# Spreads of the tower as four matmuls of 32 rows in column groups, and one order of steps for each body

## The edit

Each matmul of 128 rows in a spread becomes four matmuls of 32 rows, each into its own column group of the array. The lists by engine and the merged order are gone; every body has one list that all engines follow, and packing is two further chains (2 and 3) in that list. The whole body behind the loop takes the loop's list. SyncE also waits for the packing at the end of a body.

```diff
-def first_half(lane, tail, pack):
+def first_half(lane, tail):
...
-    rest = qkv[4:]
-    if pack:
-        for k in range(PACKS):
-            rest.insert(2 * k + 1, ("pack", lane, k))
-    return steps + rest
+    return steps + qkv[4:]
...
-def merged(one, two):
...
 TURNS = {
-    "PE": 
...
-    "ACT": 
...
-    "DVE": 
...
-    "POOL": "011000000000000001111110011100011111111111100011111110000000001101",
+    "loop": 
+        "1100011020100210210101211201001101010110110100101011010101101201010100110100201001012010101000011010"
+        "10101000010101100103131303001011010100101010111101001010301100101111113010101101310103101000",
+    "first": 
+        "2200202002000000002100200002100100100013031010001010010000100000101000000130300310100010101000001011"
+        "01010110003010013100300101010000",
+    "last": "111111011111111111111111111111111111111111101110111011111111",
 }
-def in_turns(chains, steps, turns):
-
-    left = [[step for step in reversed(chain) if step[0] in steps] for chain in chains]
+def in_turns(chains, turns):
+
+    left = [list(reversed(chain)) for chain in chains]
     order = [left[int(t)].pop() for t in turns]
...
-                ahead = max([k + 1 for k, step in enumerate(chains[0]) if step[0] == "pack"] or [0]) if plan[1] == (0,) else 0
-                order = chains[0][:ahead] + merged(chains[0][ahead:], chains[1])
-                def take(engine, steps):
-                    walk(in_turns(chains, steps, turns[engine]) if turns else order, steps)
+                chains += [[("pack", L, k) for k in range(PACKS)] if 0 in plan[L] else [] for L in range(2)]
+                order = in_turns(chains, turns)
+
+                order = [step for step in order if step[0] != "pack" or pair_next[1 - step[1]] is not None]
...
+                        packed_pairs = sum(0 in plan[1 - k] and pair_next[k] is not None for k in range(2))
+                        if packed_pairs:
+                            sp.wait_ge(pack_done, PACKS * packed_pairs)
...
                             for c in range(4):
-                                one = (lane.rs[:, c:c + 1].to_broadcast([C, D]) if groups == 1 else
-                                       lane.shared[0:C, c * D:(c + 1) * D])
-                                mm = pe.matmul(ps[:, bank_b, chunk(c)], one, ident[0:C, 0:C], start=True, stop=True)
+                                for q in range(4):
+                                    one = (lane.rs[:, c:c + 1].to_broadcast([C, 32]) if groups == 1 else
+                                           lane.shared[0:C, c * D + 32 * q:c * D + 32 * q + 32])
+                                    mm = pe.matmul(ps[32 * q:32 * q + 32, bank_b, chunk(c)], one, ident[0:C, 0:C],
+                                                   start=True, stop=True, tile_position=(0, 32 * q))
...
                                 for c in range(4):
-                                    mm = pe.matmul(ps[:, lane.bank + 2 + four, chunk(c)], big["unsum"][:, c * D:(c + 1) * D],
-                                                   lane.rec[:, :], start=True, stop=True)
+                                    for q in range(4):
+                                        mm = pe.matmul(ps[32 * q:32 * q + 32, lane.bank + 2 + four, chunk(c)],
+                                                       big["unsum"][:, c * D + 32 * q:c * D + 32 * q + 32], lane.rec[:, :],
+                                                       start=True, stop=True, tile_position=(0, 32 * q))
...
-                        take("PE", {"norm": norm, "embed": embed, "qkv": qkv, "maxima": maxima, "heads": heads, "proj": proj,
+                        walk(order, {"norm": norm, "embed": embed, "qkv": qkv, "maxima": maxima, "heads": heads, "proj": proj,
...
-            body(((0, 1), (0,)), (None, None), (2, 1), 1)
+            body(TURNS["first"], ((0, 1), (0,)), (None, None), (2, 1), 1)
             with nc.Fori(0, PAIRS // 2 - 2) as i:
-                body(both, (2 * i, 2 * i + 1), (2 * i + 4, 2 * i + 3), i + 2, TURNS)
-            body(both, (PAIRS - 4, PAIRS - 3), (None, PAIRS - 1))
-            body(((), (1,)), (PAIRS - 2, PAIRS - 1), (None, None))
+                body(TURNS["loop"], both, (2 * i, 2 * i + 1), (2 * i + 4, 2 * i + 3), i + 2)
+            body(TURNS["loop"], both, (PAIRS - 4, PAIRS - 3), (None, PAIRS - 1))
+            body(TURNS["last"], ((), (1,)), (PAIRS - 2, PAIRS - 1), (None, None))
```

More of the change, by code:

```diff
@@ L108, in just_tail @@
     return [("tail", lane, part) for part in range(4)]
[L111 to L118, removed]
-def merged(one, two):
[L123 to L131, removed]
-TURNS = {
-    "PE":
-        "0110100010101001101110100110101101010101010101011010100110101100101010010110011100001010110101011011"
-        "001100011011001011010101001010100101001101001000100101111011101010101000",
-    "ACT":
-        "1000011110010100001111111010100011100011101111000111000000011111100000111010100001101110001111000000"
-        "0010011110001100000011111000111111",
-    "DVE":
-        "0110100010101001101110100000111111011111100000011011000110101100100110010110011100001110011010101110"
-        "1111110000001101110000110100101010000000011111100010001111101101010101010000",
-    "POOL": "011000000000000001111110011100011111111111100011111110000000001101",
-}
-def in_turns(chains, steps, turns):
-    left = [[step for step in reversed(chain) if step[0] in steps] for chain in chains]
+TURNS = {
+    "loop":
[5 more added lines that the diff above has]
+    "last": "111111011111111111111111111111111111111111101110111011111111",
+}
+def in_turns(chains, turns):
+    left = [list(reversed(chain)) for chain in chains]
     order = [left[int(t)].pop() for t in turns]
-    assert not left[0] and not left[1]
+    assert not any(left)
     return order
@@ L491, in tower, with body @@
             nc.all_engine_barrier()
-            def body(plan, tails, pair_next, blank_next=None, turns=None):
+            def body(turns, plan, tails, pair_next, blank_next=None):
                 def occ(L, i):
@@ L510, in body @@
                     for half in plan[L]:
-                        chain += (first_half(L, tails[L] is not None, pair_next[1 - L] is not None),
+                        chain += (first_half(L, tails[L] is not None),
                                   second_half(L))[half]
@@ L515, in body @@
                     chains.append(chain)
-                ahead = max([k + 1 for k, step in enumerate(chains[0]) if step[0] == "pack"] or [0]) if plan[1] == (0,) else 0
-                order = chains[0][:ahead] + merged(chains[0][ahead:], chains[1])
-                def take(engine, steps):
-                    walk(in_turns(chains, steps, turns[engine]) if turns else order, steps)
-                packs = [k for k, step in enumerate(order) if step[:2] == ("pack", 0)]
-                assert not packs or ("embed", 1) not in order or packs[-1] < order.index(("embed", 1))
+                chains += [[("pack", L, k) for k in range(PACKS)] if 0 in plan[L] else [] for L in range(2)]
+                order = in_turns(chains, turns)
+                order = [step for step in order if step[0] != "pack" or pair_next[1 - step[1]] is not None]
                 def norm_io(L, n):
@@ L887, in tail @@
                                 pick_tanh(act, pick, t)
-                        take("ACT", {"norm": norm, "qkv": qkv, "heads": heads, "ff": ff, "ret_in": ret_in, "ret_qk": ret_qk,
+                        walk(order, {"norm": norm, "qkv": qkv, "heads": heads, "ff": ff, "ret_in": ret_in, "ret_qk": ret_qk,
                                      "tail": tail})
@@ L1086, in tail @@
                                 pick_slots(dve, pick, t, lane.bank)
-                        take("DVE", {"norm": norm, "embed": embed, "qkv": qkv, "maxima": maxima, "heads": heads, "proj": proj,
+                        walk(order, {"norm": norm, "embed": embed, "qkv": qkv, "maxima": maxima, "heads": heads, "proj": proj,
                                      "ff": ff, "ret_in": ret_in, "ret_qk": ret_qk, "ret": ret, "ret_out": ret_out,
@@ L1124, in tail @@
                                 pick_scatter(pool, pick, t, 0, xn_row, scattered)
-                        take("POOL", {"norm": norm, "pack": pack, "tail": tail})
+                        walk(order, {"norm": norm, "pack": pack, "tail": tail})
                         turns = sum(t is not None for t in tails)
```

## The computation

```python
def rmsnorm(x, w):                               # 197 tokens x 128 channels of each image
    norm = rsqrt(mean(x * x, axis=-1, keepdims=True) + EPS)
    return x * norm * w

def block(x, ln1w, wqkv, wo, ln2w, wg, wu, wd):  # 8 heads of 16
    q, k, v = split(rmsnorm(x, ln1w) @ wqkv.T)
    attn = softmax(einsum('bthd,bshd->bhts', q, k) * scale)
    x = x + einsum('bhts,bshd->bthd', attn, v) @ wo.T
    h2 = rmsnorm(x, ln2w)
    return x + silu(h2 @ wg.T) * (h2 @ wu.T) @ wd.T

x = patch_embed(images)                          # 16 x 16 patches, 3 colours
x = block(block(x, ...), ...)
h = rmsnorm(x, ln_f)
h = h + retention(layernorm(h))                  # k has a group norm over 8 groups
```

## The kernel as it stood

| | before |
|---|---|
| median of three runs | 5625.8 us |
| the profiled execution | 5624.18 us, span 5622.4 us |
| mean granted TensorE clock | 0.807 |
| TensorE matmuls (PE) busy | 4603.0 us, 82% |
| TensorE weight loads (PEld) busy | 3109.0 us, 55% |
| VectorE (DVE) busy | 3124.7 us, 56% |
| ScalarE (ACT) busy | 1592.9 us, 28% |
| GpSimd (POOL) busy | 1868.9 us, 33% |

### One profiled run, no edit

How to read it: one execution, slowest core, us unless ns; L and a number is a source line. 1 busy time by engine, 2 the same in 40 slices (tenths; PEclk the granted TensorE clock), 3 DMA queues, 4 the chain that set the end, 5 groups by cost and what they waited for, 6 DMA issues and landing times. The chain is left out here.

```text
span 5622.4 us, 80653 instructions
## 1 busy us (share of the span) xinstructions
PE 4603.0 (82%) x29712; PEld 3109.0 (55%) x29712; DVE 3124.7 (56%) x8850; ACT 1592.9 (28%) x3262; POOL 1868.9 (33%) x1952
## 2 busy tenths in 40 slices
PE   4788988889898888988889898877779958786891
PEld 2455555555555455555555555554469946665781
DVE  2455545545555555555555554544334479996776
ACT  1222322223222222222223222221135522222440
POOL 1123222222222222222222322221145548777671
PEclk8778889777787878789797777876689979888995
DMA  7033140422404032240422304010035532211566
GB/s 179 8 83 78 22 89 7 89 52 48 90 7 89 11 85 56 44 89 7 89 38 61 85 13 89 7 23 7 5 123 169 167 107 80 71 45 42 180 199 212
DMA packets 248093, 413.74 MB, mean 74 GB/s; under 512 B 39852, under 2 KB 147262, under 8 KB 247678
## 3 DMA queue, kind: packets, MB, share of 16 engines
q1 hardware_dynamic: 193054, 337.64, 24.6%
q0 software_dynamic: 39168, 56.80, 3.2%
q10 hardware_dynamic: 15456, 13.76, 0.7%
HBM read 216.74 MB, written 191.24 MB: 73 GB/s over the span
## 5 line engine op out<-in xcount | busy, mean ns | idle before, releaser
L805 ACT ACTIVATE shared<-ps 99x396 f32<-99x396 f32 (+1 forms) x1472 | 664.9, 499 | 1275.5 <-PE ps L646 623.6
L1099 POOL TENSOR_TENSOR rs<-eps,neg_half 99x4 f32<-99x4 f32 (+1 forms) x224 | 374.8, 1673 | 1707.9 <-DVE eps L902 1707.8
L1256 POOL DMA_INDIRECT done_rows<-m_o,m_to_row x456 | 443.2, 972 | 288.5 <-DVE m_o L1425 167.1
L962 DVE TENSOR_REDUCE mp<-ps 99x4 f32<-99x788 f32 x512 | 472.3, 971 | 99.7 <-PE ps L646 97.9
L1313 PEld LDWEIGHTS ps<-m_wt,m_g 128*128 128x128 f32 x2736 | 370.5, 191 | 45.4 <-DVE m_g L1417 9.7
L1313 PE MATMUL ps<-m_wt,m_g 128*128 128x128 f32 x2736 | 378.4, 275 | 0.8 <-DVE m_g L1417 0.8
L1117 POOL TENSOR_TENSOR two_rs<-two_eps,neg_half 99x8 f32<-99x8 f32 x32 | 52.4, 1638 | 959.4 <-DVE two_eps L1069 959.4
L689 PE MATMUL ps<-shared,vp 98*32 98x198 f32 (+1 forms) x4096 | 345.5, 421 | 6.6 <-ACT shared L805 6.6
L335 POOL DMA_INDIRECT slot_rows<-xn_row,slot x256 | 255.5, 998 | 187.1 <-DVE slot L329 115.4
L646 PE MATMUL ps<-qst,kst 64*99 64x198 f32 x2048 | 290.7, 342 | 31.5 <-ACT shared L805 18.0
L646 PE MATMUL ps<-kst,qst 64*99 64x198 f32 x2048 | 240.8, 357 | 81.0 <-DVE mp L962 55.1
(11 more groups left out here) (271 smaller groups left out, 9372.0 us busy)
## 6 DMA issues: line engine op xcount, KB each, us to landing
slot_rows<-blank SPq DMA_DIRECT2D x240, 412.5 KB
img<-x_dram SPq DMA_DIRECT2D x192, 196.0 KB
img<-x_dram SPq DMA_DIRECT2D x192, 189.0 KB
m_wt<-WM_dram SPq DMA_DIRECT2D x57, 578.0 KB
m_xrow<-slot_rows SPq DMA_DIRECT2D x114, 264.0 KB, 3.8
m_wt<-WM_dram SPq DMA_DIRECT2D x57, 450.0 KB
b_back<-done_rows SPq DMA_DIRECT2D x64, 198.0 KB
c_back<-done_rows SPq DMA_DIRECT2D x64, 198.0 KB
```

What stands on the lines that cost most here:

```text
L805: act.activation(dst, src, func, bias=bias, scale=scale).then_inc(done, 1)
L962: dve.tensor_reduce(m, ps[0:C, at:at + 2, 0:2 * TP].rearrange("p n (h t) -> p n h t", h=2)[:, :, :, 0:T], AX.X, ALU.max, negate=True).then ...
L1099: pool.tensor_tensor(lane.rs[:, 0:4 * groups], lane.eps[:, 0:4 * groups], neg_half[:, 0:4 * groups], ALU.pow).then_inc(lane.rsqrt, 1)
L1256: pool.indirect_dma_start(done_rows, bass.IndirectOffsetOnAxis(ap=to_row[:, j, c:c + 1], axis=0), o[:, j % OUT_RING, c, :], None)\
```

## Measured

Run time went down by 2.7%.

The changed kernel took 5493.7 us, the median of four runs (5484.6 to 5499.9), against 5628.4 us before: a ratio of 0.973, 95% interval 0.969 to 0.977. The two profiled executions have spans of 5482.8 and 5622.4 us, 139.6 us apart.

A forecast was written before the change was run, and what follows sets the result against it. TensorE was taken to bound the kernel. Of some 125 us saved in spreads, about 85 us would reach the end and the orders count zero: 5540 us predicted, 8 times in 10 between 5440 and 5635.

The forecast's parts named there:

- What a new spread costs: TensorE's spreads: estimated 1.55 us each at the low clock, 0.84 us at the high one; 0.48 or 0.29 us less.
- The sum over 352 spreads: All spreads on TensorE, about a third at the low clock: 0.35 us x 352, some 125 us less TensorE work.
- Two thirds of it reach the end, about 85 us: Whole kernel: with TensorE 86% busy, two thirds of the spreads' 125 us would shorten the run, about 85 us.
- The orders count zero: Step order of all engines: a better order could give 50 us, lost engine orders may cost as much; counted zero.
- The strongest way to the other side: VectorE and ScalarE wait, 10 us more in each of 15 bodies; spreads save only 50: about 5725 us (slower: 0.11).

## Review

### Why the prediction was right, and where its steps were wrong

The forecast was 5540 us, between 5440 and 5635; the kernel took 5493.7. The main cause of the outcome is the one it named: the spreads in column groups. With them alone and all orders as before, the kernel ran at 0.965 of the time before, with TensorE busy for 4416.1 us instead of 4603.0; with the new orders alone, at 1.018; with both, at 0.973.

**What a new spread costs: right.** The forecast added up one set of four matmuls in different column groups and three further sets that overlap it, and estimated 1.55 us at the low clock and 0.84 at the high one. Traced were 1.55 us, and 0.89 us with the next group starting 0.81 us after the first matmul. The sets do overlap: the instructions of a spread start in fours every 0.085 us at the high clock, and each takes some 0.25 us. The Trainium skill, TensorEngine Tiling (Array Packing), section Key Properties, says that different tiles can load weights and multiply in parallel; this trace agrees, with 32 weight loads of a spread over within 0.67 us and its 32 matmul instructions within 0.89 us, though one of them takes some 0.11 us and 0.25 us.

**The sum over 352 spreads: near.** Forecast were 125 us less of TensorE; the spreads' own rows went from 477.0 to 373.0 us, 104 us less, or 0.30 us a spread against the forecast's 0.35.

**"Two thirds of it reach the end, about 85 us": wrong.** This is the step that failed. More than all of it reaches the end. Averaged over two traces of each kind, the loop in its old lists by engine went from 3402.8 us with the old spreads to 3253.9 with the new ones, 149 us less. Idle time stayed (445.5 to 450.8 us); busy time fell by 154 us. The spreads' own rows in these loops account for 92 of them (410.8 to 318.4 us). The other 62 us are matmuls that the change doesn't touch, which ran at a higher clock: 97 and 106 us of a pass stood at the low clock with the old spreads, 77 and 89 us with the new ones. The shift stands clear of the scatter: on one chip the mean clock of the whole kernel was 0.788 to 0.808 in 13 executions before and 0.816 to 0.832 in four with the new spreads alone. The forecast counted the clock as fixed; it is part of what a change moves. Why shorter spreads raise it stays open.

**"The orders count zero": wrong in both halves, which partly cancel.** In the loop the new common list costs about 80 us with the new spreads (3334.2 against a mean of 3235.6 and 3272.2 in the four old lists): 47 us of busy time at a lower clock, 33 us of idle time. With the old spreads it costs 144 us, nearly all of it busy time, as the clock fell to 0.74; over whole executions it was 0.766 to 0.775 in four, against 0.788 to 0.808 before on the same chip. In the other three bodies the new orders bring 65.8 us on top of the spreads: they shrank by 92.8 us in all, of which the spreads alone gave 27.0. The largest part is one body: the whole body behind the loop was in the merged order and took 295.8 us; given the loop's own four lists, with the old spreads, it took 245.7 us. By the new order alone it took 252.9 us and by the new spreads alone 279.2 us, so the order gave most of it. The forecast looked at the mean pass and never at that body, which stood in the trace of before, 54 us longer than a pass with the same matmuls.

**The strongest way to the other side** was that the common list makes engines wait, 10 us in a body, while the spreads bring only 50 us. The mechanism was there and its size too large: the 33 us of added idle time over 14 passes are 2.4 us a pass. The larger part of what the list costs, busy time at a lower clock, is not this mechanism. That a tie between the engines by itself makes TensorE idle shows with a common list made from TensorE's old order: same matmuls in the same order, but 539.1 us idle in the loop against 447.8, with 86.2 us of waits for GpSimd's power of -0.5 ahead of the spreads against 51.0. The new common list gives TensorE another order. With it those waits are only 33.7 us, while the waits for VectorE's maxima of the scores grew from 38.3 to 84.6 us. That the lower clock is the price of this order is likely but not shown: with TensorE's old order in a common list the clock was 0.82 against 0.80, no more apart than two executions of one loop.

So the total came as near as it did partly by luck, through two errors of opposite sign: the gain of the spreads was put at 85 us where alone they gave 180 us between profiled spans (5622.4 to 5442.6), and the net cost of the orders on top at 0 where it was 40 us (5442.6 to 5482.8). The second figure is loose, as the ratios 0.965 (0.958 to 0.972) and 0.973 (0.969 to 0.977) touch. That the new list costs the loop time is clear: the changed kernel with the four old lists back in its loop alone took 5428.8 us, ratio 0.957 (0.951 to 0.962).

What stays open is why the new list holds the low clock longer. Between 95 and 155 us into a pass, where one lane's retention runs beside the other's attention, the clock was low for 37 us or more in each of the 14 passes of the changed kernel, and for 43 us or more with the new list and the old spreads; with the old lists it was low there for 10 us in some passes and 38 in others. Which of the steps decides it wasn't isolated.

### What to carry to other kernels

Four float32 matmuls that fill 128 rows from 99 columns went faster as four sets in column groups of 32 rows, because the sets overlap: 0.89 instead of 1.13 us here at the high clock, 1.55 instead of 2.03 at the low one. A single set of 0.34 us would not have told so; read what a further set adds. Check each body of a program against the same body elsewhere before looking inside the hot loop: one body with the same work, 54 us longer, was the cheapest gain of all. When engines follow fixed lists, a common list ties them together; judge it by TensorE's idle time and by its clock, since either can hide the other. And when a change takes work from the busiest engine, don't take its clock as given.

### What the runs showed of the hardware that was not expected

One pass of the same loop, with the same instructions, took 235.4 or 248.4 us in one execution. Two such passes of before, and the same 28 us of each, from 119 us in:

```profile
511.40:746.80 235.40, 200.78 (x1398) 124.58 (x1398) 128.14 (x302) 65.73 (x146) 58.13 (x58) 0.85 0.27 57
982.30:1230.70 248.40, 218.35 (x1398) 134.71 (x1398) 128.80 (x302) 65.62 (x146) 58.19 (x58) 0.76 0.25 54
630.40:658.40 28.00, 24.93 (x180) 13.51 (x180) 19.45 (x46) 3.08 (x8) 1.64 (x1) 0.94 0.03 8
1101.30:1129.30 28.00, 26.35 (x146) 14.33 (x147) 19.25 (x45) 1.03 (x3) 0.00 (x0) 0.51 0.03 8
```

Busy time is 17.6 us longer in the second, idle time 4.6 us shorter; the clock was 0.94 of 2.4 GHz in one and at the level of 1.2 GHz in the other. TensorE was busy 26.35 of 28 us while the clock stayed low. In the changed kernel it was the same, 36.33 of 40 us in one stretch, and all of the last 28 us of it:

```profile
2272.00:2312.00 40.00, 36.33 (x294) 20.76 (x294) 20.05 (x37) 8.43 (x20) 5.20 (x2) 0.50 0.40 51
2284.00:2312.00 28.00, 28.00 (x227) 15.08 (x224) 11.70 (x25) 6.75 (x15) 0.00 (x0) 0.50 0.07 18
```

The matmuls there are mostly narrow ones (weights of 99*32, 32*99 and 64*99 in the rows of the trace), with waits of 0.23 to 1.61 us between them at the stretch's start. The clock's records hold two values, 1.0 and 0.5. The Trainium skill, TensorE: Matmul & The Clock Gate, section What's actually happening, says that "the default state is throttled, and activity releases the throttle". By that sentence alone these two stretches should have run at the high level; in the trace they didn't, though TensorE was busy for 94% and 91% of them, and without a break in the last 28 us of the second. No run here shows why.

The scatter from one execution to the next also goes with the clock: on one chip the unchanged kernel took 5620.6 us at a mean clock of 0.808 and 5699.4 us at 0.788, with the 11 others between them.
